# Adjacency loads at slots 4, 6 and 8 of a chunk in place of slot 0, and the product's steps placed anew on TensorE

**Trace summary.** The page is one execution under the profiler, slowest core; times in us unless marked ns, Lnnn a source line. Parts: engine busy times, 40 slices in busy tenths (PEclk is TensorE's granted clock), DMA queues, the critical chain, the costliest instruction groups (busy, mean ns, idle before and its releaser), DMA issues.

```text
span 2448.7 us, 39774 instructions
## 1 busy us (share of the span) xinstructions
PE 1944.9 (79%) x9256; PEld 1294.8 (53%) x9256; DVE 2199.4 (90%) x2532; ACT 1295.2 (53%) x2284; POOL 1675.4 (68%) x1394
## 2 busy tenths in 40 slices
PE   6998766988798869896989789886989676766666
PEld 5776524564565545553655455644555343434444
DVE  5688308999999989998999899999999999999997
ACT  0111146656565647555665656565656575556442
POOL 1111128878787869777887878786877797788763
PEclk9999988999899979997999889998999798878667
DMA  8999574771467235742666147714673045211110
GB/s 311 395 412 415 184 179 129 190 206 44 140 178 214 77 113 157 198 140 63 168 192 175 61 137 205 200 44 129 179 212 91 31 105 127 53 31 43 35 35 13
DMA packets 235426, 368.04 MB, mean 150 GB/s; under 512 B 27520, under 2 KB 147968, under 8 KB 230560
## 3 DMA queue, kind: packets, MB, share of 16 engines
q1 hardware_dynamic: 221088, 344.00, 47.4%
q10 hardware_dynamic: 14080, 21.24, 2.5%
HBM read 339.70 MB, written 25.44 MB: 149 GB/s over the span
## 4 chain that ended last, share of the span: by engine, by line
POOL 35%; issue 33%; DVE 6%; PE 2%; POOLq 1%; ACT 1%; DVEq 0%; ACTq 0%
POOL big L505 29%; POOL big L495 3%; DVE yT L1185 3%; POOL big L488 2%; DVE big L1175 2%; PE bank_t L956 1%; POOLq L504 1%; POOL xo L482 1%; PE bank_d L973 1%; ACT decay L672 0%; PE bank_a L927 0%; POOL big L490 0%; PE bank_g L875 0%; DVE big L1194 0%; POOL rstd L475 0%
## 5 line engine op out<-in xcount | busy, mean ns | idle before, releaser
L505 POOL TENSOR_TENSOR big<-big,bcast 128x512 f32<-128x512 f32 x1024 | 1299.7, 1279 | 424.3 <-DVE big L1175 417.9
L1175 DVE TENSOR_TENSOR_SCAN big<-decay,state,big 128x512 f32<-128x512 f32 x1024 | 1304.5, 1274 | 84.9 <-ACT decay L672 61.4
L672 ACT ACTIVATE decay<-big,amat 128x512 f32<-128x512 f32 x1024 | 704.1, 690 | 809.6 <-DVE big L1175 801.6
L956 PE MATMUL bank_t<-ident,big 128*128 128x128 f32 x4096 | 746.6, 312 | 413.0 <-DVE yT L1185 397.5
L956 PEld LDWEIGHTS bank_t<-ident,big 128*128 128x128 f32 x4096 | 512.6, 156 | 882.8 <-DVE yT L1185 712.6
L1185 DVE SCALAR_TENSOR_TENSOR yT<-bank_t,ccol,yT 128x512 f32<-128x512 f32 x1024 | 743.3, 726 | 1.7 <-PE bank_t L956 1.3
L875 PE MATMUL bank_g<-big,adj_r 128*128 128x256 f32 x1536 | 389.3, 388 | 0.0
L875 PEld LDWEIGHTS bank_g<-big,adj_r 128*128 128x128 f32 x1536 | 280.1, 195 | 52.9 <-issue 26.2
L902 PE MATMUL bank_a<-xlnT,win_c 128*128 (+1 forms) x512 | 291.4, 658 | 2.7 <-ACT big L612 1.7
L495 POOL TENSOR_TENSOR big<-big,th 128x512 f32<-128x512 f32 x128 | 163.1, 1274 | 52.5 <-ACT th L614 52.5
L467 POOL TENSOR_TENSOR ud<-ud,mhalf 128x1 f32<-128x1 f32 x32 | 17.6, 551 | 224.0 <-DVE ud L1112 224.0
(11 more groups left out here) (105 smaller groups left out, 1580.2 us busy)
## 6 DMA issues: line engine op xcount, KB each, us to landing
big<-in_adj SPq DMA_DIRECT2D x32, 2048.0 KB, 9.1
bcast<-b_scratch SPq DMA_DIRECT2D x256, 256.0 KB, 3.7
taps<-pre_scratch SPq DMA_DIRECT2D x228, 256.0 KB, 5.2
adj_r<-in_adjT SPq DMA_DIRECT2D x384, 128.0 KB, 3.0
big<-xw_scratch SPq DMA_DIRECT2D x384, 128.0 KB, 3.6
pre_scratch<-upre ACTq DMA_DIRECT2D x56, 256.0 KB, 5.2
adj_r<-in_adjT SPq DMA_DIRECT2D x32, 256.0 KB, 8.3
taps<-in_adjT SPq DMA_DIRECT2D x32, 256.0 KB, 9.1
```

Of the source, the lines that this page charges most:

```text
L505: nc.gpsimd.tensor_tensor(drive[:, unit % DRV_SLOTS, :], du[:, g * G + q, :], bcast[:, s % B_SLOTS, :], ALU.mult).then_inc(drive_ready, 1)
L672: nc.scalar.activation(decay[unit % DEC_SLOTS][:], delta[:, g * G + q, :], ACT.Exp, scale=amat[:, g * G + q, s:s + 1]).then_inc(decay_read ...
L956: mm = nc.tensor.transpose(bank_t[b % T_BANKS][:, q * P:(q + 1) * P], hbuf[:, s % 2, q, b * P:(b + 1) * P], ident[:])
L1175: nc.vector.tensor_tensor_scan(hbuf[:, s % 2, q, :], decay[unit % DEC_SLOTS][:], drive[:, unit % DRV_SLOTS, :], state[:, s, g * G + q:g * ...
```

**Timings so far.**

| | before |
|---|---|
| median of 3 runs | 2450.97 us (2450.26 to 2450.98) |
| profiled execution, its own time | 2450.53 us |
| its span | 2448.7 us |
| DVE (VectorE) busy | 2199.4 us (90%) |
| PE (TensorE matmul) busy | 1944.9 us (79%) |
| POOL (GpSimd) busy | 1675.4 us (68%) |
| ACT (ScalarE) busy | 1295.2 us (53%) |
| first scan, last scan start | 375.7 us, 2421.7 us |
| all scans / all additions on DVE | 1304.5 us / 743.3 us |
| adj_r and xw_scratch loads of 128 KB | 384 and 384 |

**Computes.**

```python
def _L0_gnn_ref(x, adj, W, b):
    a = adj + jnp.eye(adj.shape[0], dtype=adj.dtype)
    d = jnp.sum(a, axis=1) ** (-0.5)
    a_norm = d[:, None] * a * d[None, :]
    return jax.nn.relu((a_norm @ x) @ W.T + b)

def _mamba(x, W_in, conv_w, conv_b, W_xproj, W_dt, b_dt, A_log, Dp, W_out):   # d_inner 1024, 16 states
    ...
    def step(h, ins):
        d_t, B_t, C_t, u_t = ins
        dA = jnp.exp(d_t[..., None] * A)
        h = dA * h + (d_t * u_t)[..., None] * B_t[:, None, :]
        y_t = jnp.einsum('bds,bs->bd', h, C_t)
        return (h, y_t)
    ...

x = x + _L0_gnn_ref(_layernorm(x), adj, W, b)
x = x + _L0_ffn_ref(_layernorm(x)[None], ...)[0]      # h @ W_fc1, _mamba, @ W_fc2
```

**Patch.** ADJ_AT, the slots at which SyncE's program has the loads, gets 4, 4, 4, 6, 6, 8, 8, 8 for the first eight steps of the ring in place of 0 for all of them; the other 56 still stand 6 slots behind the product that frees their place. GNN_AT gets new slots: the first steps 3, 4, 5, 7, 7, 11, 11, 13 in place of 0, 1, 2, 4, 4, 6, 7, 11, and the last 102 and 103 in place of 105 and 107. The number of loads, matmuls and bytes stays.

```diff
-GNN_AT = [0, 1, 2, 4, 4, 6, 7, 11, 11, 19, 19, 26, 28, 29, 29, 32, 33, 34, 34, 38, 38, 39, 41, 43, 43, 44, 46, 48, 49, 49, 51, 52,
-          59, 60, 61, 62, 64, 64, 66, 66, 69, 69, 71, 72, 73, 73, 75, 75, 76, 81, 82, 83, 83, 88, 97, 97, 99, 99, 101, 102, 103, 105,
-          105, 107]
+GNN_AT = [3, 4, 5, 7, 7, 11, 11, 13, 19, 19, 25, 28, 28, 29, 31, 33, 33, 34, 36, 38, 39, 39, 41, 43, 43, 44, 46, 48, 49, 49, 51, 52,
+          58, 58, 59, 61, 62, 64, 64, 66, 66, 69, 71, 72, 73, 73, 75, 75, 76, 81, 81, 82, 83, 90, 94, 96, 96, 97, 98, 99, 100, 101,
+          102, 103]
...
-ADJ_AT = [0] * ADJ_SLOTS + [x + 6 for x in GNN_AT[:NV - ADJ_SLOTS]]
+ADJ_AT = [4, 4, 4, 6, 6, 8, 8, 8] + [x + 6 for x in GNN_AT[:NV - ADJ_SLOTS]]
```

**Outcome.** Change in run time: -0.24%.

| | before | after |
|---|---|---|
| median | 2450.97 us (2447.22 to 2456.5, 10 runs) | 2445.16 us (2443.12 to 2447.67, 10 runs) |
| profiled execution, its own time / span | 2450.53 / 2448.7 us | 2445.16 / 2443.4 us |
| start of the first scan / of the last | 375.65 / 2421.72 us | 376.27 / 2416.40 us |
| four issue waits of VectorE | 18.1 us | 15.2 us |
| five loop passes, first 8 units, together | 89.52 us | 88.19 us |

The kernel became faster, but by little: the ratio is 0.9976, 95% interval 0.9966 to 0.9985, or about 5.9 us of 2451. Work and bytes are the same.

A forecast was written before the change was run, and what follows sets the result against it. VectorE was taken to bound the kernel where the change acts. Its four issue waits were to fall from 18.1 to 8 us, 10 us gained with 8 counted, giving 2443 us, range 2438 to 2452.

The forecast's parts named there:

- VectorE bounds the loop and the gain must come out of its idle time: Around the third chunk VectorE works 250.76 of 259 us; only its idle time can move, 18.1 us in four waits.
- the burst of loads lengthens VectorE's return to the top of the loop: At the chunk loop's repeat, VectorE's instruction fetch queues behind the burst's 2 MB; one wait there lasts 3.82 us.
- the waits would shrink to 2.0 us each, 10 us in all with 8 counted: At the four loop repeats, VectorE's waits fall to about ACT's 2.0 us: 8 in place of 18.1, 8 us counted.
- the new order of TensorE's steps is worth nothing by itself: In the 64 product steps, PE only has to stay clear of VectorE, so their new order gains nothing.
- the moved loads would not make TensorE wait: Products come three slots later than before, loads some 10 us ahead of them, so PE should not wait.
- the route to a slower kernel: The later burst meets PE's loop return, a 4.5 us stall exceeding 2.63 idle: 8 us more, 2459 us; slower 0.08.

**Why the prediction was right in its outcome and wrong in its main term.**

The forecast was 2443 us with a range of 2438 to 2452, faster at 0.60; measured were 2445.16 us and a ratio of 0.9976 (0.9966 to 0.9985).

**The main cause of the outcome.** The 5.9 us have two sources, and by time the first is the larger. The burst of 16 loads, moved from slot 0 to slots 4, 6 and 8, shortens the four waits that VectorE, the busiest engine, has when its loop repeats: 18.1 us before, 15.2 after. Moved alone, with the product's steps left where they were, the loads brought the waits to 14.8 us and the ratio to 0.9985 (0.9976 to 0.9994). The new slots of the product's steps take away waits of VectorE for a late TensorE: in the profiled execution 3.0 us, 1.3 in the first 8 units of the five loop passes and 1.7 in their units 58 to 69. Changed alone they gave 0.9992 (0.9983 to 1.0001), which by time alone is not clear of 1. So by time it is about 0.15% for the loads and 0.08% for the order, of 0.24% in all. That VectorE waited for TensorE is shown by the traces of all eight kernels: time was lost at units 8 and 68, in 15 of their 80 occurrences, and in each of the 15 the scan starts 0.35 us after the TensorE transposition that frees its buffer has ended; in the other 65 at least 0.43 us lie between.

**That VectorE bounds the loop and the gain must come out of its idle time: right.** The start of the last scan moved by 5.3 us, as did the span, and VectorE's idle time accounts for it: 2.9 us at the repeats and 3.0 us inside the passes, less 0.6 us that the setup took more.

**That the burst of loads lengthens VectorE's return to the top of the loop: right.** The burst was to begin about 1 us into VectorE's wait; where it was reckoned it began 2.2 us into it (1145.58 us, the wait from 1143.35 on). In the first of the four waits the queue of the loads had 79.3% of the transfer engines' time before and 25.0% after. The four waits came to 16.9 to 18.1 us in the four kernels with the loads at slot 0, and to 14.8 to 15.3 us in the three with the loads at 4, 6 and 8. The Trainium skill, page "Runtime: NRT & Kernel Launch", section "Instruction fetch mechanics", says that a taken branch to a target outside the two pages held forces a DMA fetch before execution goes on. The trace agrees in kind: one wait at each repeat of the loop, with one or two packets of an instruction queue in it.

**That the waits would shrink to 2.0 us each, 10 us in all with 8 counted: wrong, and this is the step that failed.** The price of VectorE's wait with the transfer engines quiet was taken from ScalarE's wait of 2.00 us at the same place. With the burst held back until VectorE had gone on, the four waits still took 14.7 us, 3.7 each, and ScalarE's 2.0 and 2.1. So VectorE's own return costs nearly twice ScalarE's, and the burst's part was 3.4 us of the 18.1 at most, of which the change got 2.9. The 8 us counted were nearly three times too much. What the 3.7 us consist of, and why they are longer on VectorE than on ScalarE, was not measured.

**That the new order of TensorE's steps is worth nothing by itself: wrong.** It was argued from TensorE being off the path, which holds only on average. At the top of the loop TensorE returns about 3 us late and at 1.2 GHz, where a step of the product took 1.92 us and not 1.03; with steps at slots 0, 1 and 2 between the first transpositions, two of five passes lost 0.3 and 1.0 us in their first 8 units. With the first 32 steps alone at their new slots all five passes kept 17.63 to 17.65 us, at clocks down to 0.53. With the last 32 alone at theirs, units 58 to 69 kept 25.25 us in all five, while 17.76 to 19.00 us came back at the top in three. With the last 32 put back in the changed kernel, two passes lost 0.48 us together in units 58 to 69. The clock alone does not decide it: with the last 32 new, two passes had 0.86 there, as two of the kernel before had, and lost nothing. The Trainium skill, page "TensorE: Matmul & The Clock Gate", section "What's actually happening", says that the engine's default state is throttled and that activity releases it; the trace agrees, with 0.50 granted in the kernel before from 884.0 to 887.4 us, where TensorE was busy for 0.15 us, and 0.80 to 0.87 over units 58 to 69, where it was busy for 19 to 20 of 25 to 26 us.

**That the moved loads would not make TensorE wait, and the route to a slower kernel: the first right, the second did not happen.** TensorE's idle time ahead of its first transposition of the third pass was 2.61 us after against 2.63 before, and no wait of it for a load of the ring is listed. Only with the loads held back further, until unit 5's drive was made, did the burst meet TensorE's return. The queue of the loads then had 43 to 58% of the transfer engines' time in it and nothing in the changed kernel; the return took 3.0 to 3.4 us in place of 2.6 to 3.0, and still no pass grew.

So the total came out near the forecast by luck: an overrated gain (8 us for 2.9) met one that was counted as nothing (3.0). The shorter waits alone would have left about 2448 us, inside the range but not more than 0.2% faster.

**What stays open.** How much the order gives on average: the losses that it removes differ from execution to execution (1.7, 0.4, 0.5 and 0.7 us at units 58 to 69 in the four kernels with the last 32 steps at their old slots, one profile each), and the ratio of the order alone is not clear of 1. The split of 2.9 and 3.0 us holds for one profile of each kernel; that of the loads moved alone lost only 0.4 us inside its passes. Whether the burst at slot 0 adds to the loss at the top: with the loads moved and the old order none of five passes had it, with the loads at slot 0 and the first 32 steps at their old slots five of ten had; but the clock of the kernel with the loads moved never went below 0.63, where the losing passes had 0.58 to 0.62.

**What to carry to other kernels.**

A wait that no engine ends, once per repeat of a loop, is the return to the top; move big transfers out of it, but price the rest from the same engine, or from an execution with the transfers gone, since another engine's wait says little. Here that would have given 3 us and not 8. And an engine with slack on average can still be late in a few slots, at the top of a loop or where its work stands close together: look at those slots pass by pass, between the same two instructions of the bounding engine, and keep work that can wait out of them.

**What the runs showed of the hardware.**

- The return to the top of the loop cost, with nothing of the burst under way, 3.6 to 3.8 us on VectorE, and 2.0 to 2.1 on ScalarE in the same kernel. Over all kernels the waits put down to issue there were 2.0 to 2.3 us on ScalarE and 1.3 to 1.8 on GpSimd, and TensorE stood idle for 2.6 to 3.1 us with none of the ring's loads in flight and for 3.0 to 3.4 us with the burst under way. With the loads at slot 0 VectorE's single waits were 3.8 to 5.1 us.
- The same code had its TensorE clock at 0.80 in two passes and 0.86 or 0.87 in three over the same 12 units, within one execution. Both passes at 0.80 and one at 0.87 cost time; with the last 32 steps at their new slots passes at 0.86 cost none.
- The first scan began between 373.15 and 378.93 us in the eight profiles, whose setup is the same work. That is as large as the effect studied; parts of a difference of 0.2% are read from pieces of the trace, not from totals.
